# Two transformer layers with experts: in-weights given back sooner, the gated tile in PSUM, no norm ahead of the second attention, one tile of a convolution summed on VectorE

### Which function is being tuned?

```python
x = x + _L0_attn_ref(_layernorm(x), Wq, Wk, Wv, Wo)             # softmax attention, 16 heads
x = x + _L0_xattn_ref(_layernorm(x), k, fside, ctx, ctx, 8)     # long convolution over pairs
x = x + _L0_ffn_ref(_layernorm(x), ...)                         # 16 experts, top 6, and a shared one
x = x + _L1_attn_ref(_layernorm(x), W_q, W_kv, W_o)
x = x + _L1_xattn_ref(ctx, ctx, _layernorm(x), ssm_kernel, D, 8)
x = x + _L1_ffn_ref(_layernorm(x), Wr, Wg, Wu, Wd)              # 8 experts, top 2

def _L1_attn_ref(x, W_q, W_kv, W_o):                            # per head of 16 channels
    q, kv = x @ W_q.T, x @ W_kv.T
    qf, kvf = l2_normalize(fft(q)), l2_normalize(fft(kv))       # z / sqrt(sum |z|^2), no epsilon
    return ifft(qf * cumsum(kvf, axis=1)).real @ W_o.T

def _L1_xattn_ref(k, v, q, ssm_kernel, D, head_dim):
    kv = einsum('bhil,bhjl->bijhl', k, v)
    y = causal_convolution(kv, ssm_kernel) + kv * D
    return einsum('bijhl,bhil->bjhl', y, q)                     # q is the normed x

def expert(x, W1, W3, W2):
    return (silu(x @ W1) * (x @ W3)) @ W2                       # times the router's weight
```

### What was edited?

- An in-weight tile of the ring is free for the next split when its hidden sums are done (`in_done`); before, when the output sums of its slot were done. The out-weight tile still waits for `out_done`.
- The gated tile is written into PSUM, in halves of banks that are free; its low part is made on VectorE, one unit later in VectorE's list. The low part of the out-weights goes from VectorE to GpSimd.
- The second attention turns x itself. What the norm's scale did goes away in the later normalisation; what its mean did is done by subtracting each row's mean from the two raw projection weights before they are folded, at the end of the first attention.
- The ten heads that stood after the first expert stage are placed anew: before, four ahead of the attention, four in it, two ahead of the second convolution; after, none, seven and three.
- Of the four product tiles of the second convolution, (1, 1) is laid out for a reduction on VectorE and turned on TensorE, instead of 8 matmuls with the identity.

```diff
+    def x_turned(self, pe, k, b, banks):
+        pe.wait_ge(self.x_added, (k - 1) * B + b + 1)
+        for c in range(DC):
+            last = pe.transpose(banks(c), self.x[:, b, c * P:(c + 1) * P], self.ident[:, :])
+    def add_vector(self, dve, tile_sum, ready):
+        for b in range(B):
+            ready(b)
+            dve.tensor_tensor(self.x[:, b, :], self.x[:, b, :], tile_sum(b), ALU.add).then_inc(self.x_added, 1)
...
     def split_in_hi(self, act, s):
-            act.wait_ge(self.out_done, units_through(s - self.SPLIT))
+            act.wait_ge(self.in_done, units_through(s - self.SPLIT))
...
     def split_out_hi(self, act, s):
+        if s >= self.SPLIT:
+            act.wait_ge(self.out_done, units_through(s - self.SPLIT))
...
     def split_lo_gpsimd(self, pool, s):
             self.split_lo_last(pool, s)
+            if s not in self.ALONE:
+                self.split_out_lo(pool, s)
...
-    FOLDS = ((0, 2), (1, 2), (3, 4))
+    FOLDS = ((3, 4, 2), (0, 2, 0), (1, 2, 1))
+    def sum_rows(self, dve):
+        dve.tensor_reduce(self.row_sums[:, :], self.raw[:, 0:2, :, :].rearrange("p i c n -> p (i c) n"), AX.X,
+                          ALU.add).then_inc(self.summed, 1)
+    def centre_rows(self, dve):
+        dve.scalar_tensor_tensor(out=rows, in0=self.row_sums[:, :].unsqueeze(2).to_broadcast([P, 2 * DC, D]), scalar=-1.0 / D,
+                                 in1=rows, op0=ALU.mult, op1=ALU.add).then_inc(self.centred, 1)
...
         probs_lo(M - 2)
+        ahead.sum_rows(dve)
         probs_lo(M - 1)
         output_lo(M - 2)
+        ahead.centre_rows(dve)
         output_lo(M - 1)
...
     experts:
+    gated_in = (bank[4], D), (bank[5], D)
+    if not cfg.biased:
+        gated_in = (bank[7], 0), (bank[6], D)
...
         def output_sums(slot, c, R, n):
             pe.wait_ge(sig.h_hi, n + 1)
-                pe.wait_ge(sig.h_lo, n - L + 1)
+            pe.wait_ge(sig.h_lo, n + 1)
...
-                hidden_lo(pool, R, n).then_inc(sig.h_lo, 1)
...
         for i, (slot, c, R, n) in enumerate(units):
                 gate_unit(slot, c, R, n)
+            if i >= 1:
+                gated_lo(*units[i - 1])
             if cfg.biased:
                 weigh_unit(slot, c, R, n)
             if c == 1 and slot < LAST_SPLIT:
                 ring.split_in_lo(dve, slot + 3)
-            if c == 0 and s0 < slot <= LAST_SPLIT:
-                ring.split_out_lo(dve, slot + 2)
...
-            core.norm_vector(dve, phase + 1, lambda b: ps_y(s_end, b), tile_ready)
+            core.add_vector(dve, lambda b: ps_y(s_end, b), tile_ready)
...
     convolution1:
+    ON_GPSIMD, SUMMED = (1, 0), (1, 1)
+    ON_VECTOR = ((0, 0), SUMMED, (0, 1))
...
+            if (c, b) == SUMMED:
+                times_xn_for_sum(dve, turned).then_inc(z_done, 1)
+                dve.wait_ge(z_done, 1 + ON_VECTOR.index(SUMMED))
+                dve.tensor_reduce(oT[:, :], for_sum(), AX.X, ALU.add).then_inc(o_done, 1)
...
-AT_ATTENTION1 = Place((4, 5), heads=range(6, 10))
-IN_ATTENTION1 = (Place((7, 5), heads=range(10, 12)), Place((7, 5), heads=range(12, 13)), Place((7, 5), heads=range(13, 14)))
+AT_ATTENTION1 = Place((4, 5))
+IN_ATTENTION1 = (Place((7, 5), heads=range(6, 8)), Place((7, 5), heads=range(8, 11)), Place((7, 5), heads=range(11, 12)),
+                 Place((7, 5), heads=range(12, 13)))
-AT_CONV1 = Place((7, 5), heads=range(14, 16))
+AT_CONV1 = Place((7, 5), heads=range(13, 16))
```

More of the change, by code:

```diff
@@ L180, in step, with norms_through @@
         return self.dve_steps
+    UNNORMED = 3
+    def norms_through(self, k, b):
+        return (k - (k > self.UNNORMED)) * B + b + 1
+    def x_turned(self, pe, k, b, banks):
+        pe.wait_ge(self.x_added, (k - 1) * B + b + 1)
+        for c in range(DC):
+            last = pe.transpose(banks(c), self.x[:, b, c * P:(c + 1) * P], self.ident[:, :])
+        return last
+    def add_vector(self, dve, tile_sum, ready):
+        for b in range(B):
+            ready(b)
+            dve.tensor_tensor(self.x[:, b, :], self.x[:, b, :], tile_sum(b), ALU.add).then_inc(self.x_added, 1)
     def norm_vector(self, dve, k, tile_sum=None, ready=None, together=True, between=None):
@@ L208, in apply @@
         def apply(b):
-            dve.wait_ge(self.rstd_done, k * B + b + 1)
+            dve.wait_ge(self.rstd_done, self.norms_through(k, b))
             dve.tensor_scalar(self.xn[:, b, :], self.x[:, b, :], self.mv[:, b, 0:1], self.rstd[:, b:b + 1],
@@ L232, in norm_gpsimd @@
         for b in range(B):
-            pool.wait_ge(self.var_done, k * B + b + 1)
+            pool.wait_ge(self.var_done, self.norms_through(k, b))
             pool.tensor_tensor(self.rstd[:, b:b + 1], self.vare[:, b:b + 1], self.minus_half[:, 0:1],
@@ L237, in norm_turned @@
     def norm_turned(self, pe, k, b, banks):
-        pe.wait_ge(self.xn_done, k * B + b + 1)
+        pe.wait_ge(self.xn_done, self.norms_through(k, b))
         for c in range(DC):
@@ L257, in __init__ @@
         self.loaded = core.sems("ring_", " ".join(f"loaded{k}" for k in range(self.RAW)))
-        self.in_hi, self.out_hi, self.in_lo, self.out_lo, self.lo_pool, self.out_done = core.sems(
-            "ring_", "in_hi out_hi in_lo out_lo lo_pool out_done")
+        self.in_hi, self.out_hi, self.in_lo, self.out_lo, self.lo_pool, self.in_done, self.out_done = core.sems(
+            "ring_", "in_hi out_hi in_lo out_lo lo_pool in_done out_done")
     def add_buffers(self, ctx, raw, split):
@@ L276, in load @@
         wait_from(sp, self.lo_pool, s - self.RAW + 1)
-        wait_from(sp, self.out_lo, self.shared_through(s - self.RAW))
+        wait_from(sp, self.in_lo, self.shared_through(s - self.RAW))
+        wait_from(sp, self.out_lo, s - self.RAW + 1)
         layer, t = ("L0_", s) if s < Layer0.slots else ("L1_", s - Layer0.slots)
@@ L312, in split_in_lo @@
         sub_lo(dve, self.in_l[k][:, 0, :], self.in_raw[r][:, 0, :], self.in_h[k][:, 0, :]).then_inc(self.in_lo, 1)
[L314 to L319, removed]
     def split_lo_gpsimd(self, pool, s):
@@ L330, in split_lo_alone @@
         pool.wait_ge(self.in_hi, s + 1)
-        pool.wait_ge(self.out_hi, s + 1)
         sub_lo(pool, self.in_l[k][:, 0, :], self.in_raw[r][:, 0, :], self.in_h[k][:, 0, :])
-        sub_lo(pool, self.out_l[k][:, :, :], self.out_raw[r][:, :, :], self.out_h[k][:, :, :])
+        self.split_out_lo(pool, s)
     def split_lo_last(self, pool, s):
@@ L338, in split_lo_last, with split_out_lo @@
         sub_lo(pool, self.in_l[k][:, 1, :], self.in_raw[r][:, 1, :], self.in_h[k][:, 1, :]).then_inc(self.lo_pool, 1)
+    def split_out_lo(self, pool, s):
+        k, r = s % self.SPLIT, s % self.RAW
+        pool.wait_ge(self.out_hi, s + 1)
+        sub_lo(pool, self.out_l[k][:, :, :], self.out_raw[r][:, :, :], self.out_h[k][:, :, :]).then_inc(self.out_lo, 1)
     def in_ready(self, pe, s):
@@ L346, in out_ready @@
         pe.wait_ge(self.out_hi, s + 1)
-        wait_from(pe, self.out_lo, self.shared_through(s))
+        pe.wait_ge(self.out_lo, s + 1)
 def conv_head(pe, taps, h, out, pairs):
@@ L379 @@
 class Ahead:
-    FOLDS = ((0, 2), (1, 2), (3, 4))
+    FOLDS = ((3, 4, 2), (0, 2, 0), (1, 2, 1))
+    CENTRED_FROM = DC
     def __init__(self, core, ctx):
@@ L393, in __init__ @@
         self.y = core.sbuf(ctx, "ahead_y", [P, CB, S, CW])
-        (self.raw_loaded, self.taps_loaded, self.skip_added, self.pairs_made, self.done, self.kept) = core.sems(
-            "ahead_", "raw_loaded taps_loaded skip_added pairs_made done kept")
+        self.row_sums = core.sbuf(ctx, "row_sums", [P, 2 * DC])
+        (self.raw_loaded, self.taps_loaded, self.skip_added, self.pairs_made, self.done, self.kept, self.summed,
+         self.centred) = core.sems("ahead_", "raw_loaded taps_loaded skip_added pairs_made done kept summed centred")
     def load_taps(self, sp):
@@ L406, in load_folds @@
         sp.dma_start(self.before[:, :], self.core.dram["before"]).then_inc(self.raw_loaded, 16)
+    def sum_rows(self, dve):
+        dve.wait_ge(self.raw_loaded, 16 * 6)
+        dve.tensor_reduce(self.row_sums[:, :], self.raw[:, 0:2, :, :].rearrange("p i c n -> p (i c) n"), AX.X,
+                          ALU.add).then_inc(self.summed, 1)
+    def centre_rows(self, dve):
+        rows = self.raw[:, 0:2, :, :].rearrange("p i c n -> p (i c) n")
+        dve.wait_ge(self.summed, 1)
+        dve.scalar_tensor_tensor(out=rows, in0=self.row_sums[:, :].unsqueeze(2).to_broadcast([P, 2 * DC, D]), scalar=-1.0 / D,
+                                 in1=rows, op0=ALU.mult, op1=ALU.add).then_inc(self.centred, 1)
     def add_skip(self, dve, heads):
@@ L429, in fold @@
             wait_from(pe, self.kept, f - 1)
-            (left, right), m = self.FOLDS[f // DC], f % DC
+            if f >= self.CENTRED_FROM:
+                pe.wait_ge(self.centred, 1)
+            (left, right, _), m = self.FOLDS[f // DC], f % DC
             for c in range(DC):
@@ L438, in keep_folds @@
             act.wait_ge(self.done, f + 1)
```

(84 more changed lines are left out.)

### Where does the old version spend its time?

One profiled execution on the slowest core, in us unless ns is written; L12 is line 12 of the kernel. 1 busy time (PEld: TensorE's weight loads), 2 busy tenths in 40 slices (PEclk: granted clock), 3 DMA queues, 4 the chain that ended last, 5 costly groups with the idle time before them and its releaser, 6 DMA issues.

```text
span 229.8 us, 4558 instructions; the slowest of 8 cores (223.4 to 229.8 us)
## 1 busy us (share of the span) xinstructions
PE 214.1 (93%) x1547; PEld 197.6 (86%) x1547; DVE 160.5 (70%) x371; ACT 124.6 (54%) x302; POOL 147.2 (64%) x162
## 2 busy tenths in 40 slices
PE   8889899998997999998999999969988999999995
PEld 8676699997984999998999999968556989999994
DVE  2675958788563896659999889953578356477834
ACT  2548757676755235566766676573531039455630
POOL 1359996793886996968788877772026033676621
PEclk9999999999999999999999999976999999888888
DMA  6964798908915940444554366444000004440001
GB/s 154 295 217 136 221 299 263 283 6 194 275 46 133 321 154 1 139 141 137 179 211 160 138 213 195 143 142 137 0 0 3 0 0 140 137 140 0 0 4 46
DMA packets 13670, 31.03 MB, mean 135 GB/s; under 512 B 2256, under 2 KB 6736, under 8 KB 13264
## 3 DMA queue, kind: packets, MB, share of 16 engines
q1 hardware_dynamic: 13504, 29.04, 40.8%
q0 software_dynamic: 144, 1.70, 2.3%
HBM read 30.48 MB, written 0.26 MB: 134 GB/s over the span
## 4 chain that ended last, share of the span: by engine, by line
PE 75%; DVE 10%; POOL 6%; issue 3%; DMA 3%; ACT 2%; SPq 1%; DVEq 0%; ACTq 0%; POOLq 0%
PE bank L108 18%; PE bank L110 16%; PE bank L109 16%; PE bank L1655 3%; PE bank L354 3%; PE bank L356 3%; PE bank L355 3%; DMA a_w_raw<-in_L_attn_W 3%; PE bank L609 2%; POOL a_qk L788 2%; PE bank L599 2%; PE bank L617 1%; PE bank L1227 1%; DVE a_rc L875 1%; PE bank L432 1%
## 5 line engine op out<-in xcount | busy, mean ns | idle before, releaser
L124 POOL TENSOR_TENSOR f_h_l<-f_h,f_h_h 128x256 fp32r<-128x256 f32 x39 | 32.1, 825 | 29.8 <-ACT f_h_h L120 29.8
L108 PE MATMUL bank<-f_xT_h,in_h 128*128 128x256 f32 (+1 forms) x164 | 47.4, 289 | 0.0
L110 PE MATMUL bank<-f_xT_h,in_l 128*128 128x256 f32 (+1 forms) x164 | 47.2, 288 | 0.0
L109 PE MATMUL bank<-f_xT_l,in_h 128*128 128x256 f32 (+1 forms) x164 | 47.1, 287 | 0.0
L124 POOL TENSOR_TENSOR in_l<-in_raw,in_h 128x512 fp32r<-128x512 f32 x26 | 34.7, 1335 | 14.5 <-DVE a_pp L1603 13.2
L120 ACT ACTIVATE in_h<-in_raw 128x1024 fp32r<-128x1024 f32 x21 | 22.2, 1058 | 23.5 <-PE bank L110 16.2
L108 PEld LDWEIGHTS bank<-f_xT_h,in_h 128*128 128x128 f32 (+1 forms) x164 | 32.4, 198 | 0.0
L109 PEld LDWEIGHTS bank<-f_xT_l,in_h 128*128 128x128 f32 (+1 forms) x164 | 32.3, 197 | 0.0
L110 PEld LDWEIGHTS bank<-f_xT_h,in_l 128*128 128x128 f32 (+1 forms) x164 | 32.3, 197 | 0.0
L108 PE MATMUL bank<-out_h,f_h_h 128*128 128x256 f32 (+1 forms) x82 | 24.9, 304 | 2.6 <-issue 1.4
L109 PE MATMUL bank<-out_l,f_h_h 128*128 128x256 f32 (+1 forms) x82 | 24.2, 296 | 0.0
(11 more groups left out here) (205 smaller groups left out, 603.3 us busy)
## 6 DMA issues: line engine op xcount, KB each, us to landing
in_raw<-in_L_in SPq DMA_DIRECT2D x21, 512.0 KB, 3.5
out_raw<-in_L_out SPq DMA_DIRECT2D x21, 256.0 KB, 3.8
taps_sb<-in_taps SPq DMA_DIRECT2D x2, 2048.0 KB, 12.3
a_wo_raw<-in_L_attn_Wo SPq DMA_DIRECT2D x4, 512.0 KB, 5.6
picked<-in_pick POOLq DMA_DIRECT2D x1, 1664.0 KB, 11.6
a_w_raw<-in_L_attn_W SPq DMA_DIRECT2D x4, 384.0 KB, 7.0
a_w_raw<-in_L_attn_W SPq DMA_DIRECT2D x2, 768.0 KB, 5.5
x<-in_x SPq DMA_DIRECT2D x1, 256.0 KB, 3.4
```

The source lines that it names most:

```text
L108: pe.matmul(out, lh, rh, start=start, stop=False, **more)
L109: pe.matmul(out, lh, rl, start=False, stop=False, **more)
L110: return pe.matmul(out, ll, rh, start=False, stop=stop, **more)
L124: return eng.tensor_tensor(dst, src, hi.bitcast(F32), ALU.subtract)
```

### How long did it take before?

| what | value |
|---|---|
| time, median of 3 | 232.23 us |
| the profiled execution's own time | 232.2 us |
| its span on the slowest core | 229.8 us |
| spans of the 8 cores | 223.4 to 229.8 us |
| TensorE matmuls busy | 214.1 us (93%) |
| VectorE busy | 160.5 us (70%) |
| ScalarE busy | 124.6 us (54%) |
| GpSimd busy | 147.2 us (64%) |

### What was expected?

TensorE was taken as the limit through both expert stages, with the passage between them to shorten: 1.2 + 1 + 4 - 0.7 + 1.6 = 7.1 us, minus about 0.3, so 232.2 - 6.8 = 225.4 us, range 221.8 to 228.6.

### Did it help?

The edit saved 3.3% of the run time.

| | before | after |
|---|---|---|
| time, median of 5 | 232.15 us (230.31 to 232.78) | 223.7 us (222.61 to 225.78) |
| span of the profiled execution, slowest core | 229.8 us | 221.2 us |
| spans of the 8 cores | 223.4 to 229.8 us | 218.8 to 221.2 us |
| VectorE / GpSimd busy | 160.5 / 147.2 us | 158.9 / 138.9 us |

The ratio is 0.9673 (95% interval 0.9588 to 0.9757). In some executions of either kernel some cores get a clock of 0.81 in the last stage, as six of eight did in the profiled one of before and none in the profiled one of after; the ratio leaves the most disturbed executions out and so gives 3.3%, where the two medians, 8.45 us apart, give 3.6%.

The account below looks back on a forecast made before the run.

Parts of the forecast that it names:

- The stop at the end of the first expert stage: End of the first expert stage: in-weights given back after the input sums start the split earlier, saving about 1.2 us.
- The clock behind the stop: After that stop the granted clock is 0.50; without the stop those 2.6 us may shrink by another 1.
- The missing norm: Passage into the second attention: without a norm only two turns and copies are left, about 1 us; 4 us off.
- The heads inside the attention: Second attention: heads go into gaps, three of them ahead of the second running sum; 0.7 us charged.
- The second convolution: Summing matmuls on the chain of waits: three tiles instead of four, 5.6 instead of 7.42 us; 1.6 us taken off.
- Centring the weights at no cost: Two passes over 1,024 elements, about 1.2 us, fit idle times of VectorE such as 1.48 us: no cost.
- The low part's move: Expert stages: gated tile's low part goes GpSimd to VectorE, out-weights' the other way, both off TensorE's path.
- The rival: VectorE's low part holds up output sums some 0.2 us over 41 units, clock stays lower: about 235 us; slower 0.04.
- A longer slow clock in the last stage: Last stage: a denser passage may lengthen the slower clock there, costing about 0.3 us.

### Why the prediction held, and which of its terms were off

The main cause of the 8.45 us is the wait that was moved: in-weights are given back after the input sums and no longer after the output sums. With that one wait put back in the kernel after, it took 230.5 us against 223.7; with it alone moved in the kernel before, 227.75 us against 231.19. The two figures differ because the new kernel needs the early wait more: its low part of the gated tile is made on VectorE behind the high part and the next gate.

Part of the 8.45 us is also a granted clock of 0.81 in the last stage, which cost the slowest core of before's profiled execution 3.7 us and came on none of after's. In that execution of before, cores with nothing but 0.81 had a mean clock of 0.970 and 0.971 over their span, and core 4, with the longest stretch of 0.50 and no 0.81, had 0.985. Executions without any core at 0.975 or less, and so without 0.81 by this reading, took 229.09 and 229.27 us before, 226.44 and 226.68 with the wait alone moved, and 222.61 to 223.7 after: about 6 us, of which the wait alone gives 2.6. Putting back the norm costs 1.4 us in such executions (median 224.75), the fourth tile on TensorE 1.9 (median 225.26), and the wait put back 7.1 (230.42 and 230.48).

- **The stop at the end of the first expert stage (1.2 us).** Right in mechanism, slightly small. The forecast was that ScalarE splits an in-weight tile too late, and the gated tile's copy behind it. Before, ScalarE stood 1.43 us at an in-weight split, and TensorE then 1.17 us. With the wait moved alone the stop was 0.34 us and the stage 1.55 us shorter; the whole change made it 1.38 us shorter.

- **The clock behind the stop (1 us).** Too small. Before, five of eight cores showed the lower level, 1.2 GHz (granted clock 0.50), for some 3 or 7 us in the passage, right after TensorE had stood idle; the other three had the same stop and kept 1.00. With the wait moved alone no core did, with it put back in the new kernel four did, and in the three other kernels that have the early wait none did. One core of before, 4, had some 7 us of it and full clock otherwise: its stage and hand-over took 156.10 - 92.89 = 63.21 and 162.01 - 156.10 = 5.91 us, against 62.87 and 3.84 at full clock, so 2.4 us. The Trainium skill says in "TensorE: Matmul & The Clock Gate", part 1, that the array's clock is passed at half rate unless recent activity releases it; the trace agrees, with 0.50 behind the stop and 1.00 where the stop is gone. The passage is not the only place: with the tile back on TensorE, two of eight cores showed 0.50 right behind the new stop of 1.5 us at the start of the first expert stage, and the stage took 62.14 and 62.49 us there against 61.35. Core 4, windows:

```profile
98.00:103.00 5.00, 3.68 (x29) 1.00 0.45 157
103.00:107.00 4.00, 3.80 (x19) 0.57 0.28 78
```

- **The missing norm (4 us).** Two turns and copies were to be left of statistics, normalisation and four heads of the convolution. The step was mis-sized: the time from the last addition into x to the first projection was read on a core whose heads ran at the lower clock, so part of the clock's cost was counted again. At full clock the hand-over went from 3.84 to 1.35 us, 2.49 us. With the norm and the old places put back the kernel took 224.94 us, and at full clock 1.6 us more than after.

- **The heads inside the attention (0.7 us lost).** It was 0.96 us at full clock. Three heads, each waiting for a bank that ScalarE empties, stand ahead of the second running sum on TensorE. That sum's input started on VectorE at 161.06 and takes 0.43 us, but the sum started at 162.59 us, timeline of after, core 3:

```profile
160.38 0.46 PE L376 MATMUL bank<-ahead_y,taps_sb 128*128 128x128 f32 x2 [0.46 <-ACT ahead_y L494]
...
161.06 0.43 DVE L1630 TENSOR_TENSOR a_qk<-bank,a_rn 128x256 f32<-128x256 f32 x1
...
162.59 0.60 PE L1568 MATMUL bank<-a_qk,before_sb 128*128 128x256 f32 x2
```

  No run moved the heads by themselves, so how much less another placing would cost stays open.

- **The second convolution (1.6 us).** Right: the sums on TensorE, 64 matmuls and then 48, went from 7.42 to 5.62 us on the chain of waits, and convolution and routing shrank by 1.68 us. With the tile back on TensorE the kernel took 225.83 us.

- **Centring the weights at no cost.** Right: its two passes took 1.21 and 1.57 us on VectorE, with 0.35 and 0.26 us of idle time still left ahead of the next tiles.

- **The low part's move, said to be off TensorE's path both ways.** Not so at the stops. On before's slowest core all three stops at the end of the first expert stage, of 0.49, 1.17 and 0.30 us, end 0.1 us after a low part of the gated tile, which waits for the high part; GpSimd's 0.72 us were the last link of the 1.17:

```profile
151.08 0.72 POOL L124 TENSOR_TENSOR f_h_l<-f_h,f_h_h 128x256 fp32r<-128x256 f32 x1 [1.40 <-ACT f_h_h L120]
...
151.90 0.36 PE L108 MATMUL bank<-out_h,f_h_h 128*128 128x256 f32 x1 [1.17 <-ACT f_h_h L120]
```

  The profile names the high part there, but its copy had ended at 151.00, and TensorE's list waits for both parts. Without the early wait the move to VectorE is a loss. With the late wait the first expert stage took 65.90 us with the move and 62.87 us without it; with the early wait 61.49 and 61.32, since a stop of 1.5 us at its start, where TensorE waits for VectorE's low part, eats what the move saves at its end. The rival, a VectorE that holds up the output sums, was thus real and was kept away by the other edit. What makes the tile cheap on VectorE is its place: where both its inputs lay in SBUF, a low part next to a GpSimd operation took 1.18 us (before, core 5), and with one of them in PSUM 0.42 us (after, core 4), also next to one; no run kept the tile in SBUF with VectorE making the low part of every unit:

```profile
151.99 1.18 DVE L124 TENSOR_TENSOR f_h_l<-f_h,f_h_h 96x256 fp32r<-96x256 f32 x1 [0.48 <-ACT f_h_h L120]
```

```profile
153.81 0.42 DVE L124 TENSOR_TENSOR f_h_l<-bank,f_h_h 96x256 fp32r<-96x256 f32 x1 [0.45 <-ACT f_h_h L120]
```

  The Trainium skill says in "SBUF — State Buffer", in the section on who interferes with whom, that a VectorE operation with two SBUF inputs and a GpSimd operation that reads SBUF exclude each other; the two rows agree.

- **A longer slow clock in the last stage (0.3 us lost).** Wrong in direction as far as the runs tell: the profiled execution of after shows no 0.81 at all. But 0.81 comes and goes in both kernels (two executions of after, at 225.45 and 225.78 us, have mean clocks of 0.97 on cores 4 and 5). By the mean clocks of the cores it came in 19 of 23 executions with the late wait (11 of 13 of before, 8 of 10 with the wait put back) and in 6 of 18 with the early one. So the early wait seems to make it rarer too; no run shows by what means.

The terms that were too large and too small nearly cancelled, which is luck: 6.8 us were forecast. By the segments 4.6 us are shorter work at full clock. The rest is clock on the slowest cores. The two profiled executions can be divided, 229.8 - 221.2 = 8.6 us between the slowest cores, 2 and 4: 4.6 us of shorter work, about 2.6 us of the lower level in the passage (stage and hand-over took 160.52 - 91.22 = 69.30 us, and 66.71 at full clock), 3.7 us of 0.81 in the last stage, and 2.4 us the other way, since the slowest core of after reached the first expert stage later (93.66 against 91.22 us). How the median's 8.45 us divide stays open, since the slowest core is another one in each execution.

### What carries over to other kernels?

Give back each half of a double-purpose buffer when its own last reader is done: an in-order engine that waits for a whole slot also delays everything queued behind that wait, and a stop of a microsecond on TensorE may be paid again in clock. Read a term from a core at full clock before adding a separate term for the clock, or part of it is counted twice. Judge edits in pairs: here moving the low part to VectorE was free with the early give-back and cost 3 us without it. An operation that is moved into another engine's list waits for what stands ahead of it there: look at the start of the stage as well as at its end.

### What was not expected of the hardware?

- The clock of 0.81 came in pairs of cores and not by die. Windows of the last stage of before, cores 4 and 6 of the same die:

```profile
190.00:227.00 37.00, 34.42 (x292) 1.00 0.21 72
```

```profile
190.00:229.00 39.00, 36.76 (x278) 0.83 0.20 65
```

  Cores 4 and 5 kept 1.00 while 6 and 7 had 0.81. In the profiled execution with the tile back on TensorE, only cores 6 and 7 had 0.81 in the last stage. The Trainium skill says in "TensorE: Matmul & The Clock Gate", part 1, that a current limit takes the whole die to 13/16 of the clock under dense matmuls; the level agrees (0.81), the reach does not.

- It cost 3.7 us: the last stage took 229.8 - 188.75 = 41.05 us on core 2 of before, and 37.3 us at full clock.
